# Two graph attention layers and a mixture of experts: stage ends without GpSimd's drain, one tile in four normalised on GpSimd, first comparisons two and two, the root's table a stage sooner

## The chip, the cores and the metric

The kernel runs on 1 core of one Trainium2 chip. The metric is the device time of one execution in microseconds (us). Before the change the median of 3 runs is 707.98 us (706.72 to 709.02).

## The reference

x is 4096 rows of 128 floats and adj a symmetric 4096 x 4096 matrix of 0 and 1, about one entry in a thousand set, the diagonal too. Four residual steps follow one another; `ln` subtracts a row's mean and divides by its deviation.

```
x = x + gat0(ln(x), adj)      # h = ln(x) @ W0; e = leaky(s1_i + s2_j, 0.01); att = softmax over adj > 0
                              # gat0 = h + att @ ln(x)
x = x + ln(x) @ Wf.T + bf
x = x + gat1(ln(x), adj)      # Wh = ln(x) @ W1; slope 0.2; gat1 = att @ Wh
x = x + moe(ln(x))            # 8 experts, top 2 by a gate, relu MLP 128 -> 256 -> 128, softmax of the two
```

s1 and s2 are two scalars a row (products of h with the halves of a vector a). exp(leaky(s1 + s2)) is one of two products of exponentials, according to the sign of s1 + s2, so a softmax over the neighbours needs only 0/1 masks and scaled rows.

## The kernel before, in words

x lies in SBUF as 32 tiles of 128 rows (`X`), four tiles (`SUB`) to a panel, eight panels. Four stages run one after the other: `node_stage(0)`, `attention_stage(0)`, `node_stage(1)`, `attention_stage(1)`; the last ends with the experts. Each stage is one block: five instruction lists, one an engine (TensorE = PE, VectorE = DVE, ScalarE = ACT, GpSimd = POOL, SyncE = SP), each run in its own order, held together by waits on semaphores. At the end of a block every engine drains, and all meet at a barrier (in the profile both carry line 1959) before any goes on.

`node_stage` makes the statistics of ln(x), the products with W and the vectors of exponentials. A panel is turned on PE (line 807), copied out of PSUM by ACT (line 886), multiplied with the weights on PE (line 825); ACT copies s1 and s2 (`outs`, line 844). In layer 0 the normalised rows `val` are kept as well: `add(c)` on DVE makes tiles 0 and 1 of panel c (`normalise`, line 293), `normalise_last` on ACT tiles 2 and 3 (line 860), and then DVE adds the scaled products to X (line 937). Between panels the adjacency is read in quarters of a panel's rows: POOL issues four transfers a quarter (`load_adj`, line 210) into one of two buffers `raw`, DVE turns it (`turn`, line 219), ACT makes bytes of it (`settle`, line 228). A load waits until the quarter two before has been turned (`raw_used`). In node stage 0 POOL loads the four quarters of panel 0 and two of panel 1.

A node stage ends thus: DVE scales s1 and s2 (line 995), PE spreads the maximum (line 830) and row 0 of s1 (line 836) over the partitions, DVE makes the arguments (lines 1005 to 1011), ACT copies the row (line 907), makes exponentials `BD` and `AC` (lines 909 to 911) and copies s1 for the store (line 912). Then the first comparisons, "which of s1 + s2 is above 0" for four tiles: three on DVE (`gate`, line 246), the fourth on ACT (`act_gate`, line 254). DVE last scales `BD` (line 1024; in layer 1 `VF` before it, line 1020).

`attention_stage` walks over eight panels of rows and, inside one, eight groups of columns: DVE makes two masks (lines 1197, 1202 or 1219) out of adjacency bytes and comparisons, PE multiplies them with the scaled rows `V` (line 1311). In the first panel V is made on the way (lines 1162, 1390, 1169). At the panel's end ACT reads the sums out (line 1356), POOL adds the parts (line 1506), DVE divides. In layer 0, POOL, DVE and ACT load, turn and settle the next panel's adjacency meanwhile.

ACT holds one table of functions at a time. Each node stage begins with a root of a spare value, so that the root's table is loaded then (line 868); the root proper is line 852. Exp's table comes the same way (line 855).

Of the kernel before, what the change touches and what calls it, by code (L numbers as in the profile page):

```python
# [47 lines left out]
SUB = 4  # L48
# [52 lines left out]
def gnn_moe_kernel(nc, x, adj, W0, a0, Wf, bf, W1, a1, Wg, bg, gbias, We1, be1, We2, be2, out):  # L101
# [6 lines left out]
    with ExitStack() as ctx:  # L108
# [12 lines left out]
        def stage_sem(name):  # L121
            handle = ctx2.enter_context(nc.semaphore(name))
            assert handle not in spent, name
            of_stage.append(handle)
            return handle
# [78 lines left out]
        def load_adj(pool, w, n, groups=range(GROUPS)):  # L204

            if not (isinstance(w, int) and 4 * w + n < 2):

                pool.wait_ge(raw_used, 4 * w + n - 1)
            for g in groups:
                pool.dma_start(raw[32 * g:32 * g + 32, n % 2], adj_g[w, n, g], max_dma_last_dim=4096)\  # L210
                    .then_inc(raw_ready[n % 2], 16)
# [435 lines left out]
        def node_stage(layer):  # L647
# [25 lines left out]
            if layer == 0:  # L673
                x_loaded = [stage_sem(f"{L}x_loaded{h}") for h in range(2)]
                loaded = stage_sem(L + "loaded")
                ident_ready = stage_sem(L + "ident_ready")
                weights_T = stage_sem(L + "weights_T")
                weights_in = stage_sem(L + "weights_in")
                summed_w = stage_sem(L + "summed_w")
                centred = stage_sem(L + "centred")  # L680
                centred_T = stage_sem(L + "centred_T")
                prepared = stage_sem(L + "prepared")
                kept = stage_sem(L + "kept")
                mr_ready = stage_sem(L + "mr_ready")
                val_in_act = stage_sem(L + "val_in_act")
            var_ready = [stage_sem(f"{L}var_ready{k}") for k in range(2)]
            root_ready = [stage_sem(f"{L}root_ready{k}") for k in range(2)]
            turned_done = stage_sem(L + "turned_done")
# [22 lines left out]
            chunks = [(k, c - k * ahead) for c in range(PANELS + layer * ahead) for k in range(1 + layer)  # L711
                      if 0 <= c - k * ahead < PANELS]
            step = {kc: q for q, kc in enumerate(chunks)}
            block = ctx2.enter_context(nc.Block())

            def bank_T(q):
                return PS[:, q % 2, :]
# [37 lines left out]
            @block.gpsimd  # L755
            def _(pool):
                if layer == 0:
                    nc.gpsimd.memset(val1[:, :, F], 1.0)
                    nc.gpsimd.memset(ident[:], 0.0).then_inc(ident_ready, 1)
                    pool.wait_ge(ident_ready, 1)  # L760
                    nc.gpsimd.affine_select(out=ident[:], in_=ident[:], compare_op=ALU.not_equal, fill=1.0,
                                            base=0, pattern=[[-1, P]], channel_multiplier=1).then_inc(ident_ready, 1)

                    for h in range(2):
                        pool.wait_ge(x_loaded[h], 16 * GROUPS)
                        load_adj(pool, 0, h)
                    load_adj(pool, 0, 2)
                    load_adj(pool, 0, 3)
                    load_adj(pool, 1, 0)
                    load_adj(pool, 1, 1)  # L770
                else:
                    clear_spent(pool)

                    for c in range(PANELS):

                        pool.wait_ge(turned_done, step[0, c] + 1)
                        if c == PANELS - 1:
                            pool.wait_ge(stats_read, 1)
                        nc.gpsimd.tensor_tensor(tiles(c), tiles(c), bias_row.rearrange("p (o f) -> p o f", o=1)  # L779
                                                .to_broadcast((P, SUB, F)), ALU.add).then_inc(bias_in, 1)  # L780
# [83 lines left out]
            @block.scalar  # L864
            def _(act):
                if layer == 0:
                    act.wait_ge(ident_ready, 2)
                nc.scalar.activation(spare[:, 0:1], ident[:, 0:1], ACT.Sqrt)
                if layer == 0:
                    act.wait_ge(weights_T, 1)  # L870
                    nc.scalar.copy(W_T[:, 0:2, :].rearrange("p k f -> p (k f)"), PS[:, 6, 0:2 * P])\
                        .then_inc(weights_in, 1)
                    act.wait_ge(centred_T, 1)
                    nc.scalar.copy(W_back[:, :, 0:F], PS[:, 7, 0:2 * P].rearrange("p (k f) -> p k f", k=2))
                    nc.scalar.copy(Wf_back, PS[:, 7, 2 * P:3 * P])
                    nc.scalar.copy(W_back[:, :, F:F + 2], PS[:, 6, 0:4].rearrange("p (k f) -> p k f", k=2))\
                        .then_inc(prepared, 1)
                    root(act, 0)
                for q, (k, c) in enumerate(chunks):
                    if layer == 1 and q == 1:  # L880
                        root(act, 0)
                    act.wait_ge(turned_done, q + 1)
                    if q >= 2:

                        act.wait_ge(prod_done, q - 1)
                    nc.scalar.copy(x_T[q % 2], bank_T(q)).then_inc(turned_in, 1)
                    if layer == 1 and q == len(chunks) - 1:
                        root(act, 1)
                    if q and chunks[q - 1][0] == layer:
                        outs(act, q - 1)  # L890
                    if layer == 0:
                        if c == 1:
                            normalise_last(act, 0)
                        if c:
                            normalise_last(act, c)
                        if c in (1, 3, 5):
                            settle(act, 0, c // 2)
                        if c == 2:
                            root(act, 1)
                            exp_table()  # L900
                outs(act, len(chunks) - 1)
                if layer == 0:
                    settle(act, 0, 3)
                else:
                    exp_table()
                act.wait_ge(row0_done, 1)
                nc.scalar.copy(s1_row[:, 0, :], PS[:, 7, :]).then_inc(rows_loaded[layer], 16)  # L907
                act.wait_ge(args_ready, 1)
                nc.scalar.activation(BD[:, 0, :], warg[:, 2, :], ACT.Exp).then_inc(exps_ready, 1)
                nc.scalar.activation(BD[:, 1, :], warg[:, 2, :], ACT.Exp, scale=alpha).then_inc(exps_ready, 1)  # L910
                nc.scalar.activation(AC[:], warg[:, 0:2, :], ACT.Exp).then_inc(exps_ready, 1)
                nc.scalar.copy(s1_T[0:TILES, :], PS[0:TILES, 6, 0:P]).then_inc(s1T_in, 1)

                act.wait_ge(neg_ready, 1)
                act.wait_ge(rows_loaded[layer], 16)
                act_gate(0, 0).then_inc(all_gates_last[layer], 1)

            @block.vector
            def _(dve):
                def add(c):  # L920

                    q = step[0, c]
                    if layer == 0:
                        for t in (SUB * c, SUB * c + 1):
                            last = normalise(val[:, t, :], t)
                        last.then_inc(val_in, 1)
                    dve.wait_ge(prod_done, q + 1)
                    if layer == 1:
                        dve.wait_ge(bias_in, c + 1)
                    else:  # L930

                        dve.wait_ge(s12_in, c + 1)
                        dve.wait_ge(val_in, c + 1)
                        dve.wait_ge(val_in_act, c + 1)
                    for s in range(SUB):
                        t = SUB * c + s
                        last = nc.vector.scalar_tensor_tensor(X[:, t, :], products(q)[:, s, 0:F], rstd[:, t:t + 1],
                                                              X[:, t, :], ALU.mult, ALU.add)
                    last.then_inc(x_added, 1)
# [72 lines left out]
                if layer == 0:  # L1012
                    add(PANELS - 1)

                dve.wait_ge(rows_loaded[layer], 16)
                gate(0, 0, (0, 1, 2)).then_inc(all_gates[layer], 1)
                dve.wait_ge(exps_ready, 2)
                if layer == 1:

# [2 lines left out]
                        .then_inc(factors_ready, 1)  # L1022
                    dve.wait_ge(factors_ready, 1)
                nc.vector.tensor_scalar(BD[:], BD[:], V_SCALE * LOW, None, ALU.mult)


        def attention_stage(layer):
# [31 lines left out]
            def over(eng, a, b, body):  # L1059
# [4 lines left out]
                else:  # L1064
                    for w in range(a, b):
                        body(w)
            block = ctx2.enter_context(nc.Block())

            @block.sync
            def _(sp):  # L1070
# [374 lines left out]
            def _(act):  # L1445
# [17 lines left out]
                if layer == 0:  # L1463
# [8 lines left out]
                        end_panel(act, w, True)  # L1472
                    for j in range(SUB, PANELS):
                        gate_last(act, PANELS - 1, j, False)
                    end_panel(act, PANELS - 1, False)
                else:
                    for w in range(1, PANELS):
# [507 lines left out]
```

## Time and profile before

| | us |
|---|---|
| median of 3 runs | 707.98 |
| the profiled execution's own time | 707.82 |
| its span, first to last instruction | 706.1 |
| busy: PE | 620.2 (88%) |
| busy: DVE | 572.5 (81%) |
| busy: ACT | 464.5 (66%) |
| busy: POOL | 298.3 (42%) |

Times in the rows count from the span's start. The profiled execution is 0.16 us below the median; 1.72 us of it lie outside the span. The stages in the span: node 0 from 0 to 47, attention 0 to 290, node 1 to 323, attention 1 with the experts to 706. A stage's worth is read within the stage, at what ends last before the barrier.

### The profile page before, as it was taken

The numbers are of one execution on the slowest core, as the hardware profiler recorded it, in microseconds if no ns is written. First come the engines' busy times: TensorE is split into PE (matmuls) and PEld (weight loads), VectorE is DVE, ScalarE is ACT, GpSimd is POOL, SyncE is SP. The second block draws the span as 40 slices with busy tenths as digits, with TensorE's granted clock in tenths as the row PEclk, the third lists the DMA queues.
The fourth block names the chain that finished last, engine by engine and source line by source line (L and its number), as shares of the span: only waits on it lengthen the run. The fifth ranks groups of instructions, "written<-read, shape, count | busy, mean of one in ns | idle before, by whom it ended". The sixth has DMA issues, their size and how long they took to land.

```text
span 706.1 us, 17227 instructions
## 1 busy us (share of the span) xinstructions
PE 620.2 (88%) x5932; PEld 532.2 (75%) x5932; DVE 572.5 (81%) x1434; ACT 464.5 (66%) x735; POOL 298.3 (42%) x415
## 2 busy tenths in 40 slices
PE   3628899999999999795999999989999989999980
PEld 2526788888888888694788888868787877788870
DVE  5879998988988977789987878797978887757494
ACT  2859888777786872468867575647777546565640
POOL 3312254344352310220032146565766617777771
PEclk9959999999999999897999999999999999999996
DMA  9967788989989800000060041021100216442445
GB/s 163 102 70 60 70 67 80 96 76 88 80 80 95 72 11 0 0 1 17 1 77 17 1 135 32 24 84 27 35 25 8 62 42 142 125 126 71 135 153 163
DMA packets 48947, 47.87 MB, mean 68 GB/s; under 512 B 7494, under 2 KB 42134, under 8 KB 48886
## 3 DMA queue, kind: packets, MB, share of 16 engines
q0 software_dynamic: 22464, 25.08, 31.4%
q1 hardware_dynamic: 25270, 20.44, 12.2%
q10 hardware_dynamic: 1152, 1.57, 0.9%
q8 instruction: 35, 0.57, 0.3%
q14 instruction: 26, 0.20, 0.1%
HBM read 84.74 MB, written 12.66 MB: 138 GB/s over the span
## 4 chain that ended last, share of the span: by engine, by line
PE 44%; issue 4%; POOL 2%; ACT 2%; DVE 1%; DMA 1%; POOLq 0%; DVEq 0%; ACTq 0%
PE PS L1311 31%; PE PS L1724 5%; PE PS L1750 4%; POOL ys L1666 2%; PE PS L1693 1%; PE PS L1718 1%; PE PS L1744 1%; PE PS L1338 1%; ACT work L254 1%; DVE X L1906 1%; DMA V<-ys 1%; PE PS L492 0%; DMA ys<-work,mask 0%; PE PS L506 0%; ACT work L1356 0%
## 5 line engine op out<-in xcount | busy, mean ns | idle before, releaser
L1311 PE MATMUL PS<-V,work 128*128 128x258 f16 x4048 | 458.4, 275 | 33.4 <-DVE work L1202 17.2
L1311 PEld LDWEIGHTS PS<-V,work 128*128 128x128 fp8e4 x4048 | 394.0, 98 | 96.0 <-issue 40.9
L254 ACT ACTIVATE work<-s_row,s_big 128x512 uint8<-128x512 f32 (+1 forms) x268 | 211.7, 862 | 77.4 <-DVE work L1197 70.8
L1197 DVE TENSOR_TENSOR work<-mask,work 128x512 uint32<-128x512 uint32 x128 | 94.8, 740 | 58.8 <-PE PS L1311 46.1
L246 DVE TENSOR_SCALAR work<-s_row,neg_s 128x512 uint8<-128x512 f32 (+1 forms) x244 | 141.0, 580 | 0.5 <-ACT s_row L907 0.5
L210 POOL DMA_DIRECT2D raw<-in_adj x128 | 70.7, 557 | 120.3 <-DVE turned L219 101.5
L1219 DVE TENSOR_TENSOR work<-mask,work 128x512 uint32<-128x512 uint32 x126 | 93.4, 741 | 0.1
L582 POOL DMA_INDIRECT xs<-mask x56 | 62.4, 1115 | 33.1 <-issue 16.6
L1356 ACT ACTIVATE work<-PS,AC 128x258 f32<-128x258 f32 x128 | 51.9, 475 | 36.7 <-PE PS L1311 32.9
L1506 POOL TENSOR_TENSOR work<-work 128x258 f32<-128x258 f32 x56 | 44.4, 803 | 71.9 <-ACT work L1356 68.5
L228 ACT ACTIVATE mask<-turned 128x2048 uint16 (+2 forms) x36 | 61.6, 1714 | 8.2 <-DVE turned L219 8.2
L1843 DVE SCALAR_TENSOR_TENSOR mask<-PS,mask 128x512 f16<-128x512 f32 x52 | 34.9, 688 | 26.9 <-ACT mask L1796 26.5
L1750 PE MATMUL PS<-mask 128*128 (+1 forms) x612 | 48.4, 220 | 0.0
L1796 ACT ACTIVATE mask<-PS 128x512 f16<-128x512 f32 x52 | 30.8, 596 | 19.5 <-PE PS L1724 14.5
L1750 PEld LDWEIGHTS PS<-mask 128*128 128x128 f16 x612 | 39.9, 97 | 4.4 <-issue 0.2
L219 DVE STREAM_TRANSPOSE turned<-raw 128x1024 uint32<-128x1024 uint32 x32 | 39.6, 1238 | 1.4 <-ACT mask L228 0.9
L1666 POOL DMA_INDIRECT ys<-mask x36 | 34.8, 967 | 11.0 <-issue 10.7
L1724 PE MATMUL PS<-s_row,mask 128*128 128x128 f16 x420 | 37.3, 224 | 0.9 <-ACT s_row L1789 0.8
L1666 POOL DMA_INDIRECT ys<-work,mask x34 | 33.3, 980 | 10.4 <-issue 10.1
L1724 PEld LDWEIGHTS PS<-s_row,mask 128*128 x420 | 28.6, 97 | 7.9 <-issue 1.8
L1390 ACT ACTIVATE V<-work 128x516 f16<-128x516 f32 x32 | 19.7, 638 | 11.5 <-DVE work L1162 11.5
L779 POOL TENSOR_TENSOR X<-X,raw 128x512 f32<-128x512 f32 x8 | 8.7, 1088 | 41.6 <-PE PS L807 41.6
(211 smaller groups left out, 583.2 us busy)
## 6 DMA issues: line engine op xcount, KB each, us to landing
raw<-in_adj POOLq DMA_DIRECT2D x128, 128.0 KB, 6.2
mask<-xs SPq DMA_DIRECT2D x70, 64.5 KB, 1.9
s_row<-s_rows SPq DMA_DIRECT2D x14, 256.0 KB, 3.3
V<-ys SPq DMA_DIRECT2D x7, 512.0 KB, 4.9
X<-in_x SPq DMA_DIRECT2D x8, 256.0 KB, 5.3
mask<-in_L_ffn_W SPq DMA_DIRECT2D x2, 1024.0 KB
out_x<-X ACTq DMA_DIRECT2D x24, 64.0 KB
xs<-raw SPq DMA_DIRECT2D x2, 516.0 KB
```

The lines of the kernel that those rows point to most:

```text
L210: pool.dma_start(raw[32 * g:32 * g + 32, n % 2], adj_g[w, n, g], max_dma_last_dim=4096)\
L228: part = nc.scalar.mul(mask[:, w, panels.start:panels.stop, 4 * P * n:4 * P * n + 4 * P].bitcast(U16), turned[:].rearrange("p c i -> p (c ...
L246: last = nc.vector.tensor_scalar(gate8[j % 2][:, :, s], s1_row[:, w % 2, :], neg_s2[:, SUB * j + s:SUB * j + s + 1], float(ONE_BYTE), ALU. ...
L254: last = nc.scalar.activation(gate8[j % 2][:, :, s], s1_row[:, w % 2, :], ACT.Relu, scale=BIG, bias=s2_big[:, SUB * j + s:SUB * j + s + 1])
L582: nc.gpsimd.indirect_dma_start(out=xs[:, :], out_offset=bass.IndirectOffsetOnAxis(ap=slots[:, v, n:n + 1], axis=0), in_=xrow[:, v % ROWS_K ...
L1197: nc.vector.tensor_tensor(m1, adj_w, gate8[j % 2].rearrange("p i s -> p (i s)").bitcast(U32), ALU.bitwise_and).then_inc(m1_ready, 1)
L1219: nc.vector.tensor_tensor(m2, adj_w, m1, ALU.bitwise_xor).then_inc(masks_ready, 1)
L1311: last = nc.tensor.matmul(acc(ib, m), lhs[:, s, ib * P:ib * P + P], V[m][:, SUB * j + s, :], start=(j == 0 and s == 0), stop=(j == PANELS ...
L1356: last = nc.scalar.activation(scaled[ib % 2][:, m, :], acc(ib, m), ACT.Identity, scale=AC[:, m, bass.ds(w * SUB + ib, 1)])
L1666: nc.gpsimd.indirect_dma_start(out=ys[:, :], out_offset=bass.IndirectOffsetOnAxis(ap=row_to[:, SUB * g + s:SUB * g + s + 1], axis=0), in_= ...
L1724: last = nc.tensor.matmul(PS[:, bank, s * P:s * P + P], W1_p[:, w_part, bass.ds(at_cols[g][s] + b * P, P)], xT[g % 2][:, x_part, s * P:s * ...
L1750: last = nc.tensor.matmul(PS[:, bank, s * F:s * F + F], hid[u % 2][:, h_part, b, s * P:s * P + P], W2_p[:, w_part, cols], start=False, sto ...
```

## The change

It does four things. Both kinds of stage open their block with `no_gpsimd_drain=True`, so that POOL goes to the barrier without its drain. In node stage 0 POOL normalises the first tile of each panel, its queue interleaved with three of the six loads; DVE keeps the second tile and waits for POOL's by a new semaphore. The first comparisons are two on DVE and two on ACT, in both layers; at the same place ACT's copy of the row goes behind the two exponentials of BD, and DVE scales BD (and VF) ahead of its comparisons. The root's table of node stage 1 is loaded in the last panel of attention 0, in front of ACT's readout of the sums.

```diff
@@ both stages
-            block = ctx2.enter_context(nc.Block())
+            block = ctx2.enter_context(nc.Block(no_gpsimd_drain=True))
@@ node stage, POOL, layer 0
-                    load_adj(pool, 0, 2)
-                    load_adj(pool, 0, 3)
-                    load_adj(pool, 1, 0)
+                    for c in range(PANELS):
+                        pool.wait_ge(mr_ready, 1 + c // SUB)
+                        t = SUB * c
+                        nc.gpsimd.tensor_scalar(val[:, t, :], X[:, t, :], mean[:, t:t + 1], rstd[:, t:t + 1],
+                                                ALU.subtract, ALU.mult).then_inc(val_in_pool, 1)
+                        if c in (1, 3, 5):
+                            load_adj(pool, (c + 3) // 8, (c + 3) // 2 % 4)
                     load_adj(pool, 1, 1)
@@ node stage, ACT
-                nc.scalar.activation(spare[:, 0:1], ident[:, 0:1], ACT.Sqrt)
-                if layer == 0:
+                    nc.scalar.activation(spare[:, 0:1], ident[:, 0:1], ACT.Sqrt)
...
-                act.wait_ge(row0_done, 1)
-                nc.scalar.copy(s1_row[:, 0, :], PS[:, 7, :]).then_inc(rows_loaded[layer], 16)
                 act.wait_ge(args_ready, 1)
                 nc.scalar.activation(BD[:, 0, :], warg[:, 2, :], ACT.Exp).then_inc(exps_ready, 1)
                 nc.scalar.activation(BD[:, 1, :], warg[:, 2, :], ACT.Exp, scale=alpha).then_inc(exps_ready, 1)
+                act.wait_ge(row0_done, 1)
+                nc.scalar.copy(s1_row[:, 0, :], PS[:, 7, :]).then_inc(rows_loaded[layer], 16)
...
-                act_gate(0, 0).then_inc(all_gates_last[layer], 1)
+                act_gate(0, 0, (2, 3)).then_inc(all_gates_last[layer], 1)
@@ node stage, DVE
-                        for t in (SUB * c, SUB * c + 1):
-                            last = normalise(val[:, t, :], t)
-                        last.then_inc(val_in, 1)
+                        normalise(val[:, SUB * c + 1, :], SUB * c + 1).then_inc(val_in, 1)
+                        dve.wait_ge(val_in_pool, c + 1)
...
-                dve.wait_ge(rows_loaded[layer], 16)
-                gate(0, 0, (0, 1, 2)).then_inc(all_gates[layer], 1)
...
                 nc.vector.tensor_scalar(BD[:], BD[:], V_SCALE * LOW, None, ALU.mult)
+                dve.wait_ge(rows_loaded[layer], 16)
+                gate(0, 0, (0, 1)).then_inc(all_gates[layer], 1)
@@ attention stage, ACT, layer 0, last panel
+                    nc.scalar.activation(smax[:, 0:1], ident[:, 0:1], ACT.Sqrt)
                     end_panel(act, PANELS - 1, False)
```

## Rows read from the trace of the kernel before

**Rows 1.** The page's chain that ended last: share of the span by engine.

```profile
PE 44%; issue 4%; POOL 2%; ACT 2%; DVE 1%; DMA 1%; POOLq 0%; DVEq 0%; ACTq 0%
```

**Rows 2.** Line 1959, end of node 0: engine, op, count, ns min/median/max, start us.

```profile
L1959 POOLq DRAIN  x1: 8631/8631/8631, 38.3 to 38.3; - x1
...
L1959 ACTq DRAIN  x1: 1214/1214/1214, 42.4 to 42.4; - x1
L1959 DVEq DRAIN  x1: 1526/1526/1526, 42.6 to 42.6; - x1
```

**Rows 3.** Line 1959 at the ends of attention 0, node 1 and attention 1.

```profile
L1959 DVEq DRAIN  x1: 369/369/369, 289.6 to 289.6; - x1
...
L1959 DVEq DRAIN  x1: 216/216/216, 322.3 to 322.3; - x1
...
L1959 POOLq DRAIN  x1: 9927/9927/9927, 685.3 to 685.3; - x1
```

**Rows 4.** Timeline, end of node 0: start, us, instruction, idle before and its releaser.

```profile
41.74 0.58 ACT L907 COPY s_row<-PS 128x512 f32<-128x512 f32 x1 [2.89 <-PE PS L836]
...
42.76 0.86 ACT L254 ACTIVATE work<-s_row,s_big 128x512 uint8<-128x512 f32 x1
...
47.35 1.30 DVE L1162 TENSOR_TENSOR work<-V,BD 128x516 f32<-128x516 f32 x2 [3.23 <-PEq L1959]
```

**Rows 5.** Timeline, middle of node 0.

```profile
26.75 2.15 POOL L210 DMA_DIRECT2D raw<-in_adj  x4 [4.93 <-DVE turned L219]
...
31.24 0.57 DVE L293 TENSOR_SCALAR V<-X,mean,rstd 128x128 f32<-128x128 f32 x2
...
34.44 1.13 DVE L937 SCALAR_TENSOR_TENSOR X<-PS,rstd,X 128x128 f32<-128x128 f32 x4 [0.80 <-ACT S L844]
```

**Rows 6.** Groups by form, 14 to 47 us: busy, mean ns, idle before, releasers.

```profile
L210 POOL DMA_DIRECT2D raw<-in_adj x20 | 10.7, 545 | 17.8 <-DVE turned L219 14.9 <-DMA X<-in_x 3.0
...
L937 DVE SCALAR_TENSOR_TENSOR X<-PS,rstd,X 128x128 f32<-128x128 f32 x32 | 9.0, 345 | 2.3 <-ACT S L844 1.0 <-DVE V L293 1.0 <-ACT V L860 0.2
...
L293 DVE TENSOR_SCALAR V<-X,mean,rstd 128x128 f32<-128x128 f32 x16 | 4.6, 332 | 0.0
```

**Rows 7.** Groups by form of POOL over the whole span.

```profile
L1424 POOL CAST raw<-turned 128x128 f16<-128x128 f32 x1 | 0.6, 612 | 0.1
...
L1426 POOL CAST raw<-ident 128x128 f16<-128x128 f32 x1 | 0.4, 372 | 0.0
```

**Rows 8.** Timeline, start of node 1.

```profile
290.20 1.28 ACT L868 ACT_TABLE_LOAD   x1 [2.75 <-PEq L1959]
...
291.06 2.13 POOL L779 TENSOR_TENSOR X<-X,raw 128x512 f32<-128x512 f32 x2 [29.60 <-PE PS L807]
...
292.14 1.12 DVE L275 TENSOR_TENSOR work<-stats 128x32 f32<-128x32 f32 x1
...
293.19 0.20 DVE L276 TENSOR_TENSOR work<-stats 128x32 f32<-128x32 f32 x1
...
294.18 0.23 ACT L852 ACTIVATE work<-work 128x32 f32<-128x32 f32 x1 [2.02 <-DVE work L280]
...
295.28 1.07 DVE L289 TENSOR_SCALAR work<-work 128x32 f32<-128x32 f32 x1
```

**Rows 9.** Timeline, end of node 1.

```profile
320.25 0.18 DVE L1011 TENSOR_SCALAR work<-work 128x32 f32<-128x32 f32 x1
320.27 0.58 ACT L907 COPY s_row<-PS 128x512 f32<-128x512 f32 x1 [0.21 <-PE PS L836]
...
321.29 0.86 ACT L254 ACTIVATE work<-s_row,s_big 128x512 uint8<-128x512 f32 x1
...
322.93 1.30 DVE L1162 TENSOR_TENSOR work<-V,raw 128x516 f32<-128x516 f32 x2 [0.40 <-PEq L1959]
```

**Rows 10.** Timeline of ACT, end of attention 0.

```profile
273.35 1.58 ACT L254 ACTIVATE work<-s_row,s_big 128x512 uint8<-128x512 f32 x2 [1.45 <-DVE work L1197]
283.89 2.24 ACT L1356 ACTIVATE work<-PS,AC 128x258 f32<-128x258 f32 x5 [8.96 <-PE PS L1311]
```

More of the change, by code:

```diff
@@ L685, in node_stage @@
                 val_in_act = stage_sem(L + "val_in_act")
+                val_in_pool = stage_sem(L + "val_in_pool")
             var_ready = [stage_sem(f"{L}var_ready{k}") for k in range(2)]
@@ L1066, in over @@
                         body(w)
-            block = ctx2.enter_context(nc.Block())
+            block = ctx2.enter_context(nc.Block(no_gpsimd_drain=True))
             @block.sync
```

## The prediction

> **What bounds the kernel now.** I read the chain that ended last first [rows 1]: PE has 44% of it, the long mask products of both attention stages and the experts, which no edit touches. So the change can pay only where stages meet, and there I read line 1959, the drains and the barrier, and then the timeline on both sides.
>
> At the end of node 0 the reader is to see one engine late: POOL's drain begins at 38.3 us and lasts 8.63, to 46.93, while ACT's drain ends at 43.6 and DVE's at 44.1 [rows 2]. The next stage's first instruction, line 1162, starts at 47.35 with 3.23 us of idle time before it [rows 4]. So 2.8 us pass in which POOL alone is late, its own last instruction being done; the drain begins just as the four transfers of its last load are issued, so I take it to wait for their landing. The next stage has no use for that quarter until panel 0 is well under way.
>
> At the other ends POOL's drain is not last: attention 0 and node 1 end with DVE's (289.6 + 0.37; 322.3 + 0.22), and at the kernel's end POOL's is over at 695.2, 10.9 us before the span ends [rows 3].
>
> **The change part by part.** *The drain.* It is worth something at node 0 alone; elsewhere 0, as another engine ends last. At node 0 the barrier then follows whichever engine is late next. Barrier to line 1162 took 47.35 - 46.93 = 0.42 us, and 322.93 - 322.52 = 0.41 at node 1 [rows 2 to 4, 9]. What I need is the new end of DVE and of ACT.
>
> *Two comparisons on each.* DVE had ended at 44.1 with three. ACT: the copy of the row starts at 41.74, after 2.89 us of waiting for PE; the one comparison starts at 42.76 [rows 4]. The 1.02 us between are the copy (0.58) and four small instructions, so (1.02 - 0.58) / 4 = 0.11 each. Two of them, BD's exponentials, now run ahead of the copy in ACT's idle time: the comparisons start at 42.54. Two cost 1.58 [rows 10]. ACT would end at 44.12; DVE, one comparison lighter, ends earlier. ACT is late next.
>
> *One tile in four on POOL.* DVE loses 8 of 16 normalisations at 4.6 / 16 = 0.29 us, 2.3 us in all [rows 6]. Six lie ahead of the scaling of s1 and s2 that releases PE's row and so ACT's copy: 1.7 us at most. Not all of it comes through: in this stretch DVE waited 1.0 us for ACT's copy of s1 and s2, 0.80 of it in one place [rows 5, 6]. ACT does that copy behind the settling of the quarter that DVE turns, so that it moves only as far as the turn moves. Ahead of the second turn two normalisations are gone: 0.6 us, and that is what I take. Bounds: 0 and 1.7. POOL's own price isn't in the trace; the nearest rows are its casts of the same 128x128 tile, 0.37 and 0.61 us [rows 7]; I take 0.4. It is hidden: the tile of panel 4, behind the load issued from 26.75 to 28.90 [rows 5], would be ready at about 29.3 (29.5 at 0.61), and DVE came to that panel at 31.24. Two POOL tiles lie ahead of each of three loads, but the loads wait for a turn anyway (17.8 us of idle time before them [rows 6]), so POOL's transfers go out when they did. The wait that DVE gets stands in front of line 937; behind it are the next turn and with it the next load, ACT's settling and PE's later panels, which (d) prices. With 0.6 ACT ends at 43.52 and line 1162 starts at 43.94: **3.4 us sooner**.
>
> *The same exchange at node 1 costs.* There ACT didn't wait (0.21 us [rows 9]). Exponentials can't start before the arguments, 320.25 + 0.18 = 320.43; two at 0.11 put the copy at about 320.70 instead of 320.27 (with 0.05 for the semaphore). The comparisons start 0.43 - 0.22 later than 321.29, at 321.50, and end 1.58 later, at 323.08. Before, DVE's drain ended last, at 322.52 [rows 3]. So the stage ends 0.56 later: **+0.56 us**. DVE's lighter share is no help; ACT is the one that ends last. ACT's copy of s1 goes 0.2 later too, and SP's store behind it; row 1, which is read back from it, is wanted only at the end of panel 0.
>
> *The root's table.* Its load, 1.28 us at 290.20, leaves the start of node 1 [rows 8]. In attention 0 it lies in front of a wait of 8.96 us for PE [rows 10]; were that cover gone, it would cost 1.28. At node 1 the root ran at 294.18 after 2.02 us of idle waiting for DVE's statistics, so the load was hidden. Bounds: 0 and 1.3 gained. A little may come through: panel 0's products run sooner, so panel 2 is turned sooner, and POOL's addition for it blocks DVE less: line 289 took 1.07 us there. I take **-0.25 us**.
>
> Sum: -3.41 + 0.56 - 0.25 = -3.1. The profiled execution took 707.82 us, 0.16 under the median: 707.82 - 3.1 = **704.7 us**. What starts sooner stays sooner: no transfer of the next stage is wanted at once.
>
> **The rivals.** *(a) POOL blocks DVE.* Line 275 on DVE, two SBUF inputs, took 1.12 us beside POOL's line 779 (1.07 each), where the next alike took 0.20 [rows 8]. In node 0 POOL's tiles of panels 2 and 3 fall behind the second half's load, just where DVE makes its small statistics and a normalisation; two blocks of up to 0.61 [rows 7] turn the 0.6 gained into 0.6 lost. Line 1162 at 45.2, total -2.2 + 0.3: 705.9, with 706.1 if the 0.25 goes too. Were all eight to hit, 8 x 0.61 - 2.3 = 2.6 lost: line 1162 at 47.1, total 0, 707.9. Against it: most POOL tiles fall beside turns and instructions with a source in PSUM.
>
> The Trainium skill ("SBUF — State Buffer", Who interferes with whom) says that a DVE instruction with two SBUF inputs, or in a two-port mode, and a GpSimd instruction that reads SBUF shut each other out for a whole instruction; the trace agrees, with 1.12 us against 0.20.
>
> *(b) The wait stays.* Something else in the barrier or at the start of attention 0 wants the transfers: line 1162 at 47.35 as before, node 1 +0.3: 708.1. For it: that the drain waits for landing is inferred from its length. Against it: nothing in attention 0's first instructions reads `raw`.
>
> *(c) The table is loaded again* in front of node 1's root, where it would stand on DVE's path: +1.28 + 0.25 on the forecast, 706.2. For it: the two lie in different blocks.
>
> *(d) Slower: POOL's queue becomes the bound.* Tiles of panels 4 and 6 stand behind loads that wait for a turn. A load's four issues take 4 x 0.535 = 2.14 us [rows 6]. With everything 0.6 sooner, tile 4 is due at 30.6 and ready at 28.9 if POOL takes 0.61: 1.7 us of slack. To be slower by 0.3% the forecast must lose 5.2 us: 2.6 at each of two places beyond the slack, so POOL 4.3 us later at each, which is an issue of 1.6 us instead of 0.535, or a tile of 5 us. At 5 us an added tile it gives about 711. The casts speak against it.
>
> **How the numbers follow.** This kernel's measurement tells 0.3% from no change: faster is below 705.9 us, slower above 710.1. Forecast 0.60: node 0 gains 2.8 to 4.5 (0 to 1.7 through), node 1 costs 0.56 less 0 to 1.3, so 702.6 to 705.6; nearly all faster. (a) 0.19, about 706, a third of it faster. (b) 0.09, same. (c) 0.07, a third faster. (d) 0.05, slower. Faster 0.59 + 0.06 + 0.02 = 0.67; slower 0.05; same 0.28. Range 702.8 to 706.6: (b), (d) and the worse part of (a) lie above it.
>
> **What would show it.** Right: no POOL drain at line 1959; at the end of node 0 ACT's drain ends last, about 43.5; line 1162 near 43.9; the second turn about 0.6 sooner; at node 1 ACT's second comparison ends near 323.1 less the shift, and line 1162 starts 0.3 later in the stage; table load inside ACT's wait at the end of attention 0 and none at line 852. Wrong: line 293 or lines 274 to 290 in node 0 much longer than before (a); line 1162 still at 47 (b); a table load before the root (c); DVE waiting for POOL at line 937 (d). A gain far from 3 us with all of these right would mean that the attention stage gives it back.

## The result, and the profile after

The changed kernel took 703.99 us (median of 6, 702.4 to 704.8) against 708.37 us (6 runs, 706.72 to 710.22) for the kernel before on the same chip: ratio 0.9934, 95% interval [0.9914, 0.9954], which is 4.7 us (3.3 to 6.1). The forecast was 704.7 us, 3.1 us less than the profiled execution before, a ratio of 0.9956: the gain is half as large again as the forecast, whose ratio lies just outside the interval. The profiled execution took 702.61 us with a span of 700.9 (before 707.82 and 706.1).

The page of the kernel after, with its part on busy time and the chain that ended last. PE's share of the chain has gone from 44 to 45%, POOL's from 2 to 1 [rows 1].

```profile
PE 619.0 (88%) x5932; PEld 531.5 (76%) x5932; DVE 568.1 (81%) x1424; ACT 466.4 (67%) x737; POOL 304.6 (43%) x423
...
PE 45%; issue 3%; ACT 2%; DVE 2%; DMA 1%; POOL 1%; DVEq 0%; ACTq 0%; POOLq 0%
```

The drains at the end of node 0 (line 1964 is line 1959 of before; ns, then start). There is none of POOL's. DVE is done at 42.8 and ACT at 42.95, the last; before it was POOL's at 46.93 [rows 2].

```profile
L1964 DVEq DRAIN  x1: 1561/1561/1561, 41.2 to 41.2; - x1
L1964 ACTq DRAIN  x1: 1348/1348/1348, 41.6 to 41.6; - x1
```

The timeline of the same stretch (start, us, instruction, idle before). POOL still issues its last load, at 36.73, but nobody waits for it. The order on ACT is the new one, with the exponential ahead of the copy of the row and two comparisons behind it, and attention 0's first product (line 1165, was 1162) starts at 43.38, not 47.35 [rows 4]. Its idle time before is 0.67 us, not 3.23.

```profile
36.73 2.19 POOL L210 DMA_DIRECT2D raw<-in_adj  x4 [1.71 <-DVE turned L219]
...
40.21 0.23 ACT L911 ACTIVATE BD<-work 128x32 f32<-128x32 f32 x1 [1.83 <-DVE work L1014]
40.57 0.59 ACT L914 COPY s_row<-PS 128x512 f32<-128x512 f32 x1
41.35 1.57 ACT L254 ACTIVATE work<-s_row,s_big 128x512 uint8<-128x512 f32 x2
...
43.38 1.30 DVE L1165 TENSOR_TENSOR work<-V,BD 128x516 f32<-128x516 f32 x2 [0.67 <-PEq L1964]
```

The end of node 1. Before, DVE's drain ended last, at 322.52 [rows 3]; now ACT's does, 0.8 us behind DVE's.

```profile
L1964 DVEq DRAIN  x1: 940/940/940, 317.2 to 317.2; - x1
L1964 ACTq DRAIN  x1: 1672/1672/1672, 317.3 to 317.3; - x1
```

Where the 5.2 us of the two spans lie, by the starts of the same instructions in both traces. This table is called the ledger below; "scaling of s" is line 995, where DVE scales s1 and s2.

| stretch | before | after | difference | forecast |
|---|---|---|---|---|
| start to the first statistics of X (X has landed) | 7.86 | 7.60 | -0.26 | 0 |
| from there to the first product of attention 0 | 39.49 | 35.78 | -3.71 | -3.41 |
| attention 0, to the first statistics of node 1 | 242.88 | 242.95 | +0.07 | 0 |
| node 1, to its scaling of s | 27.96 | 27.73 | -0.23 | -0.25 |
| from there to the first product of attention 1 | 4.74 | 5.32 | +0.58 | +0.56 |
| attention 1 to the end of the span | 383.17 | 381.52 | -1.65 | 0 |

The rows of node 0 and node 1 fit the forecast, almost too well; the last row is in none of its terms. The experiments ask whether each row has the cause that was given for it.

### The profile page after: what moved, and what is told of

It is laid out like the page before. It is cut to its first block, busy times and chain, and to the rows that moved or that the text cites. A ratio compares the mean times of both kernels' runs of the same rounds, so it can differ in the third digit from the quotient of the medians.

```text
span 700.9 us, 17238 instructions
## 1 busy us (share of the span) xinstructions
PE 619.0 (88%) x5932; PEld 531.5 (76%) x5932; DVE 568.1 (81%) x1424; ACT 466.4 (67%) x737; POOL 304.6 (43%) x423
## 3 DMA queue, kind: packets, MB, share of 16 engines
q10 hardware_dynamic: 1152, 1.57, 0.8%
## 4 chain that ended last, share of the span: by engine, by line
PE 45%; issue 3%; ACT 2%; DVE 2%; DMA 1%; POOL 1%; DVEq 0%; ACTq 0%; POOLq 0%
PE PS L1314 31%; PE PS L1729 5%; PE PS L1755 5%; PE PS L1723 1%; PE PS L1698 1%; POOL ys L1671 1%; PE PS L1749 1%; PE PS L1341 1%; ACT work L254 1%; DVE X L1911 1%; DMA V<-ys 1%; ACT turned L473 0%; PE PS L492 0%; DMA ys<-work,mask 0%; PE PS L506 0%
## 5 line engine op out<-in xcount | busy, mean ns | idle before, releaser
L246 DVE TENSOR_SCALAR work<-s_row,neg_s 128x512 uint8<-128x512 f32 (+1 forms) x242 | 137.9, 571 | 0.0
L1749 PE MATMUL PS<-raw,mask 128*128 128x128 f16 x102 | 22.3, 219 | 3.2 <-DVE mask L1848 1.9
```

The costliest lines, as they stand in the source:

```text
L246: last = nc.vector.tensor_scalar(gate8[j % 2][:, :, s], s1_row[:, w % 2, :], neg_s2[:, SUB * j + s:SUB * j + s + 1], float(ONE_BYTE), ALU. ...
```

## The experiments

One table for all, read from their traces as above. "X" is the time at which X has landed; "row" is the length of PE's eight products that make the row of s, just ahead of ACT's copy; "clock" is the granted clock in four microseconds of attention 1's panel work (468 to 472 us where attention 1 begins late, 464.5 to 468.5 where it begins early).

| kernel | median us | ratio and 95% interval | X | row | first product of attention 0 | node 1 to its scaling | then to attention 1 | attention 1 to the end | clock |
|---|---|---|---|---|---|---|---|---|---|
| before | 708.37 | | 7.86 | 1.92 | 47.35 | 27.96 | 4.74 | 383.17 | 0.61 |
| after | 703.99 | 0.9934 [0.9914, 0.9954] | 7.60 | 1.61 | 43.38 | 27.73 | 5.32 | 381.52 | 1.00 |
| e1, no drain alone | 704.21 | 0.9951 [0.9937, 0.9964] | 7.60 | 1.06 | 43.57 | 27.69 | 4.80 | 382.40 | 1.00 |
| e2, all but the drain | 708.99 | 1.0011 [1.0001, 1.0021] | 7.49 | 1.92 | 47.84 | 27.73 | 5.27 | 383.78 | 0.64 |
| e3, last load later | 704.11 | 0.9950 [0.9934, 0.9967] | 7.56 | 1.06 | 43.73 | 27.76 | 4.73 | 382.82 | 1.00 |
| e4, node 1 as before | 702.58 | 0.9927 [0.9914, 0.9940] | 7.92 | 1.06 | 43.15 | 27.44 | 4.80 | 382.24 | 1.00 |
| e5, no tile on POOL | 705.45 | 0.9954 [0.9937, 0.9972] | 7.60 | 1.92 | 44.09 | 27.63 | 5.32 | 382.28 | 1.00 |
| e6, POOL's tiles twice | 703.42 | 0.9926 [0.9909, 0.9944] | 7.40 | 1.06 | 43.90 | 27.73 | 5.32 | 381.77 | 1.00 |
| e7, table in node 1 | 703.40 | 0.9933 [0.9914, 0.9953] | 7.47 | 1.06 | 43.67 | 27.83 | 5.32 | 382.21 | 1.00 |
| e8, node 0 held | 706.79 | 0.9970 [0.9959, 0.9981] | 7.54 | 1.92 | 46.95 | 27.73 | 4.80 | 382.96 | 0.57 |

The before of e1 to e4 took 708.04 us on their chip, that of e5 to e8 708.6.

**e1: the drain alone.** The kernel before, with this one argument in both stages:

```
-            block = ctx2.enter_context(nc.Block())
+            block = ctx2.enter_context(nc.Block(no_gpsimd_drain=True))
```

> The kernel before with the drain's removal alone. Theory 1 (a stage ends with its latest engine; at the end of node 0 that was POOL, draining until 46.93 us, and next DVE, until 44.1): line 1162 of attention 0 starts at 44.1 + 0.42 = 44.5 us instead of 47.35, node 1 as before, so 2.8 us less, a ratio of 0.996; the rest of the change's gain at node 0 (43.38 there) is the tiles on POOL. Rival (the tiles on POOL and the exchange of comparisons make the gain, the drain is only along): no change, ratio 1.000. Beside it: in the profile of before PE's clock fell in the sixth panel of attention 1 (a mean of 0.61 from 468 to 472 us) and in that of after it did not, which is 1.5 us; if that is chance, each of these runs shows it or not whatever its edit.

Measured: 3.5 us by the ratio (2.5 to 4.5; the 2.8 that the drain was given lies inside), and in the trace the first product starts 3.78 us sooner. The drains of its node 0 say where more than 2.8 comes from:

```profile
L1959 ACTq DRAIN  x1: 1229/1229/1229, 40.5 to 40.5; - x1
L1959 DVEq DRAIN  x1: 2191/2191/2191, 40.9 to 40.9; - x1
```

```profile
37.73 0.21 DVE L995 TENSOR_TENSOR S<-S,rstd 128x64 f32<-128x64 f32 x1
...
38.23 0.49 PE L830 MATMUL PS<-ident,smax 128*128 128x128 f32 x2 [0.97 <-DVE smax L998]
...
38.66 1.06 PE L836 MATMUL PS<-ident,S 128*128 128x128 f32 x8
...
39.81 0.59 ACT L907 COPY s_row<-PS 128x512 f32<-128x512 f32 x1 [0.54 <-PE PS L836]
...
41.72 1.29 DVE L246 TENSOR_SCALAR work<-s_row,neg_s 128x512 uint8<-128x512 f32 x3
```

DVE, with its three comparisons, is the next late engine, as forecast, but it is done at 43.09 and not at 44.1 as in the kernel before [rows 2]. In the kernel before the same lines are:

```profile
38.45 0.21 DVE L995 TENSOR_TENSOR S<-S,rstd 128x64 f32<-128x64 f32 x1
...
38.94 0.79 PE L830 MATMUL PS<-ident,smax 128*128 128x128 f32 x2 [2.10 <-DVE smax L998]
...
42.74 1.30 DVE L246 TENSOR_SCALAR work<-s_row,neg_s 128x512 uint8<-128x512 f32 x3
```

DVE's comparisons begin 1.02 us sooner in e1: X landed 0.26 us sooner in this execution, from there to the scaling of s it took 0.46 us less, and PE spread the maximum, for which DVE waits, in 0.49 us instead of 0.79. That PE also made the row in 1.06 us instead of 1.92 brought DVE nothing: ACT's copy of the row was over at 40.40, 1.3 us before the comparisons. The stretch from 39 to 41 us has the granted clock (third from the end, ahead of the share of the DMA and GB/s) at 0.91 in e1:

```profile
39.00:41.00 2.00, 0.71 (x7) 0.52 (x5) 1.62 (x9) 1.46 (x7) 0.00 (x0) 0.91 0.96 77
```

and at 0.50, the lower of PE's two levels, in the kernel before:

```profile
39.00:41.00 2.00, 2.00 (x9) 1.94 (x10) 1.22 (x7) 0.00 (x0) 0.15 (x1) 0.50 1.05 90
```

While POOL's drain ended at 46.93, such differences between executions made none at the end of node 0; without it they come through. Where the 0.46 us come from was not tried.

**e2: everything but the drain.** The kernel after, with the plain `nc.Block()` in both stages.

> The changed kernel with POOL's drain put back in both kinds of stage. Theory 1: POOL's last load is issued from 36.7 us as in the changed kernel, 0.3 sooner than before, so the drain ends near 46.6 and the first product of attention 0 (line 1162 before, 1165 after) starts near 47.0 instead of 43.4: all that the tiles on POOL win is lost in the wait, and node 1 costs its 0.35. Against the kernel before: 0.0 us, ratio 1.000. Rival (tiles and comparisons make the gain): line at 44.5 or sooner, ratio 0.995.

Measured: nothing is left of the gain, and 0.8 us (0.1 to 1.5) is lost. The trace has +0.5 us for the two comparisons at node 1 (4.74 to 5.27) and +0.5 at node 0, where the first product starts at 47.84, not near 47.0 as expected: the load that was to be issued sooner began at 37.16 us, after 37.01 in the kernel before. At the end of node 0 ACT and DVE are done by 44 us and POOL's drain is back, ending at 47.48:

```profile
L1964 POOLq DRAIN  x1: 8976/8976/8976, 38.5 to 38.5; - x1
L1964 DVEq DRAIN  x1: 1191/1191/1191, 42.1 to 42.1; - x1
L1964 ACTq DRAIN  x1: 1336/1336/1336, 42.6 to 42.6; - x1
```

So at node 0 the other edits can be worth something only once the drain is gone.

**e3: the drain kept, the transfer moved.** The forecast inferred from its length alone that the drain waits for the last load to land. Here the kernel before keeps its drains, but POOL issues that load as its first act of attention 0:

```
                     load_adj(pool, 1, 0)
-                    load_adj(pool, 1, 1)
...
+                if layer == 0:
+                    load_adj(pool, 1, 1)
                 for c in range(PANELS):
```

> The kernel before, drain kept, but the sixth adjacency load (the last of POOL's queue in node 0) is issued as POOL's first work in attention 0 instead. Theory 1 with a drain that waits for POOL's transfers to land: the drain now starts near 33.5 us, ends with the landing of the fifth load, about 41 to 42, and DVE ends the stage: line 1162 at 44.5, 2.8 us less, ratio 0.996. The turn of that quarter (57 us before) still finds it loaded. Rival (a drain behind transfers has a length of its own, 8.6 us, whatever is in flight): the drain ends at 42.2 us; the same time, told apart only by the drain's end. Second rival (the drain ends when POOL's engine has been quiet, transfers or not): it ends near 35.

Measured: 3.5 us, the same as without the drain. POOL's drain still takes 9.4 us, but it begins at 32.5, behind the load before, and ends at 41.9, ahead of DVE's at 43.37:

```profile
L1960 POOLq DRAIN  x1: 9407/9407/9407, 32.5 to 32.5; - x1
L1960 ACTq DRAIN  x1: 1212/1212/1212, 40.7 to 40.7; - x1
L1960 DVEq DRAIN  x1: 2174/2174/2174, 41.2 to 41.2; - x1
```

The drain moved by the place of the load and by nothing else, so it is a load that makes it late. Whether it waits for the landing or has a length of its own behind any load, its end could not tell here: 41 to 42 us was expected of the one, 42.2 of the other. The landings can. This is the last of the four transfers of the load ahead of the drain, with the us from its issue to its landing, in the kernel before, in e2 and in e3:

```profile
raw<-in_adj POOLq DMA_DIRECT2D x1, 128.0 KB, 7.3
raw<-in_adj POOLq DMA_DIRECT2D x1, 128.0 KB, 7.6
raw<-in_adj POOLq DMA_DIRECT2D x1, 128.0 KB, 8.3
```

They were issued at 38.61, 38.81 and 32.79 us and so landed at 45.9, 46.4 and 41.1. The drains end at 46.93, 47.48 and 41.9, some 1 us behind that each time, while their lengths go from 8.6 to 9.4. So it is the landing that the drain waits for; and attention 0 does not want that quarter early, since its issue begins at 46.85 us here instead of 37.01, without a loss.

**e4: node 1 as before.** The kernel after, but in the second node stage ACT copies the row first, DVE compares three and ACT one, as in the kernel before:

```
-                act_gate(0, 0, (2, 3)).then_inc(all_gates_last[layer], 1)
+                act_gate(0, 0, (2, 3) if layer == 0 else (3,)).then_inc(all_gates_last[layer], 1)
...
+                if layer == 1:
+                    dve.wait_ge(rows_loaded[layer], 16)
+                    gate(0, 0, (0, 1, 2)).then_inc(all_gates[layer], 1)
```

> The changed kernel with layer 1's stage end as before (copy of the row first, three comparisons on DVE and one on ACT, BD scaled last); layer 0 keeps the change. Theory: the two comparisons on ACT end node 1 0.58 us later than before, which hides 0.23 of the earlier table: from the scaling of s1 and s2 to the first product of attention 1 it takes 5.32 us in the changed kernel and 4.74 before; here 4.74 again, and the whole is 0.6 us faster than the changed kernel, ratio to before about 0.9925 if the changed kernel's is 0.9934. Rival (comparisons on ACT are no loss, since DVE's exponentials are scaled sooner): no difference from the changed kernel, 5.3 us in this stretch.

Measured: from the scaling of s to attention 1 it takes 4.80 us, not 5.32, so the +0.56 us of the forecast is real and the exchange on ACT is its cause. e4 takes back the order and the second comparison together; by the traces, counted from the scaling of s, ACT's comparisons begin at 3.29 us in the kernel after and at 3.10 in e4, and last 1.57 us against 0.86, so most of it is the second comparison. DVE's drain ends last again:

```profile
L1972 ACTq DRAIN  x1: 1229/1229/1229, 316.3 to 316.3; - x1
L1972 DVEq DRAIN  x1: 210/210/210, 317.7 to 317.7; - x1
```

Its median, 702.58 us, is the lowest of all that ran. It beats the kernel before; the 0.5 us by the ratios against the changed kernel is less than the intervals of the two can tell, and rests on the trace.

**e5: no tile on POOL.** The kernel after, with DVE normalising both tiles of each pair and POOL only loading.

```
-                        normalise(val[:, SUB * c + 1, :], SUB * c + 1).then_inc(val_in, 1)
-                        dve.wait_ge(val_in_pool, c + 1)
+                        for t in (SUB * c, SUB * c + 1):
+                            last = normalise(val[:, t, :], t)
+                        last.then_inc(val_in, 1)
```

> The changed kernel, but DVE normalises tiles 0 and 1 again and POOL only loads. The prediction's term: 0.6 us come through to the end of node 0, so the first product of attention 0 starts at 44.0 instead of 43.4 and the whole is 0.6 us slower than the changed kernel (ratio to before 0.9942 if the changed kernel's is 0.9934). Rival, from the run with the drain's removal alone, which ended node 0 at the same time as the changed kernel with DVE normalising all: the tiles on POOL win 0.2 us or less, since line 937's group waits for ACT or for DVE's own single tile anyway; then no difference.

Measured: ratio 0.9954 against 0.9934, with intervals that overlap, so the time alone settles nothing. In the traces attention 0 begins 0.7 us later than in the kernel after, but not because of the tiles: X lands at 7.60 us in both, and DVE scales s 30.38 us behind that here and 30.34 there. The 0.7 us comes behind the scaling, on PE, whose clock is at its lower level here (0.50 from 36 to 41 us). In e5:

```profile
38.47 0.79 PE L831 MATMUL PS<-ident,smax 128*128 128x128 f32 x2 [1.55 <-DVE smax L998]
...
39.27 1.92 PE L837 MATMUL PS<-ident,S 128*128 128x128 f32 x8
...
41.27 0.59 ACT L910 COPY s_row<-PS 128x512 f32<-128x512 f32 x1 [0.38 <-PE PS L837]
```

and in the kernel after:

```profile
38.43 0.49 PE L835 MATMUL PS<-ident,smax 128*128 128x128 f32 x2 [2.43 <-DVE smax L1001]
38.87 1.61 PE L841 MATMUL PS<-ident,S 128*128 128x128 f32 x8
```

Here ACT, the last engine, waits for the row, so that its length counts. The rival's 0.2 us or less is what the trace shows. The groups by form, 14 to 44 us, of the kernel after:

```profile
L940 DVE SCALAR_TENSOR_TENSOR X<-PS,rstd,X 128x128 f32<-128x128 f32 x32 | 9.0, 344 | 3.1 <-ACT S L849 1.7 <-DVE V L293 0.9 <-PE PS L830 0.2
...
L771 POOL TENSOR_SCALAR V<-X,mean,rstd 128x128 f32<-128x128 f32 x8 | 6.3, 790 | 2.2 <-DVE work L970 2.1
...
L293 DVE TENSOR_SCALAR V<-X,mean,rstd 128x128 f32<-128x128 f32 x8 | 2.8, 345 | 0.0
```

and the same lines of e5:

```profile
L937 DVE SCALAR_TENSOR_TENSOR X<-PS,rstd,X 128x128 f32<-128x128 f32 x32 | 9.0, 344 | 1.7 <-DVE V L293 1.0 <-ACT S L845 0.5 <-PE PS L826 0.2
...
L293 DVE TENSOR_SCALAR V<-X,mean,rstd 128x128 f32<-128x128 f32 x16 | 4.6, 332 | 0.0
```

DVE gives up 4.6 - 2.8 = 1.8 us of work and waits 3.1 - 1.7 = 1.4 us more at line 940, 1.2 of it for ACT's copy of s: the work left, and a wait for ACT came in its place.

**e6: each tile on POOL twice.** The kernel after, with every tile of POOL's computed a second time into scratch.

```
-                        nc.gpsimd.tensor_scalar(val[:, t, :], X[:, t, :], mean[:, t:t + 1], rstd[:, t:t + 1],
-                                                ALU.subtract, ALU.mult).then_inc(val_in_pool, 1)
+                        for dst in (V[0][:, t, 0:2 * F].bitcast(F32), val[:, t, :]):
+                            last = nc.gpsimd.tensor_scalar(dst, X[:, t, :], mean[:, t:t + 1], rstd[:, t:t + 1],
+                                                           ALU.subtract, ALU.mult)
+                        last.then_inc(val_in_pool, 1)
```

> The changed kernel, but POOL does each of its eight tiles twice (once into an unused place), 0.79 us more each by the changed kernel's trace. Theory (POOL's tiles are hidden behind its loads and beside instructions that don't want the shared port): the sixth panel's tile is 1.6 later, due 3 us later, so no more than 0.3 us slower. Rival (a) of the prediction (POOL blocks DVE for a whole instruction): DVE's normalisations and small statistics of the second half, which took 0.41 instead of 0.31 us and 0.32 instead of 0.17 in the changed kernel, are hit twice as often: 0.5 to 1.2 us slower. Rival (d) (POOL's queue): 1.6 us a load, 3 us slower or more.

Measured: 3.1 us of POOL work at each of four places, where the kernel after has 1.6, moves the first product from 43.38 to 43.90, and the time by nothing that the intervals can tell (0.9926 against 0.9934). The fourth turn waits 1.00 us for its load (0.46 in the kernel after). That load is issued right behind the tiles, at 26.25 us, as early as in the kernel after (26.26), but lands at 35.7 and not at 35.1. In e2, with the tiles made once, it landed at 35.5, so the tiles are not shown to be the cause. The rows of e6:

```profile
23.02 3.15 POOL L772 TENSOR_SCALAR V<-X,mean,rstd 128x128 f32<-128x128 f32 x4
...
26.25 2.22 POOL L210 DMA_DIRECT2D raw<-in_adj  x4
...
35.83 1.25 DVE L219 STREAM_TRANSPOSE turned<-raw 128x1024 uint32<-128x1024 uint32 x1 [1.00 <-DMA raw<-in_adj]
```

So rival (d), 3 us or more, is dead: POOL's queue holds twice the tiles at a loss of tenths. From X's landing to the scaling of s it takes 31.18 us, 0.84 more than in the kernel after and 0.3 more than in e2 and e7 (30.88), all three with the tiles made once. Rival (a) is dead as well: DVE's normalisation takes 373 ns in the mean here and 492 at most, 345 in the kernel after and 332 in e5 without tiles, so 0.3 us over eight with POOL's work doubled and 0.1 as it is.

```profile
L293 DVE TENSOR_SCALAR V<-X,mean,rstd 128x128 f32<-128x128 f32 x8 | 3.0, 373 | 0.0
```

**e7: the table in node 1.** The kernel after, with the load of the root's table put back to the start of each node stage and taken out of attention 0.

```
-                    nc.scalar.activation(spare[:, 0:1], ident[:, 0:1], ACT.Sqrt)
+                nc.scalar.activation(spare[:, 0:1], ident[:, 0:1], ACT.Sqrt)
+                if layer == 0:
...
-                    nc.scalar.activation(smax[:, 0:1], ident[:, 0:1], ACT.Sqrt)
```

> The changed kernel with the root's table loaded at the start of node 1 again. Theory: the load stands in front of panel 0's copy only, the root still waits for DVE's statistics; from the first statistics to the scaling of s1 and s2 node 1 took 27.96 us before and 27.73 in the changed kernel, so 0.23 us slower than the changed kernel (0.25 was predicted). Rival: that 0.23 is PE's clock at the stage's start, which differs from run to run, and the table is worth nothing: the stretch takes 27.7 to 28.0 whatever the edit.

Measured: the same time, 0.9933. From node 1's first statistics to its scaling it takes 27.83 us; the other changed kernels take 27.44 to 27.73, and e1 and e3, which load the table in node 1 as well, 27.69 and 27.76. The load stands in ACT's wait here, as it did in attention 0:

```profile
286.60 1.28 ACT L873 ACT_TABLE_LOAD   x1 [2.82 <-PEq L1963]
...
290.53 0.23 ACT L857 ACTIVATE work<-work 128x32 f32<-128x32 f32 x1 [1.97 <-DVE work L280]
```

The root waits 1.97 us for DVE's statistics although the table is loaded in front of it. The six kernels that load it in attention 0 (the kernel after, e2, e4, e5, e6, e8) have a mean of 27.67 us, the four that load it in node 1 (the kernel before, e1, e3, e7) 27.81: 0.1 us, less than the six differ among themselves. So the table is not shown to bring more than that, and the -0.23 us of the ledger is not the table's.

**e8: node 0 held back.** The last row of the ledger, 1.65 us in attention 1, where no edit touches the work. There the profile of before shows PE's granted clock falling in a panel, that of after doesn't. That could be an accident of two executions, or hang on when the stage begins. So e8 is e4 with five needless comparisons on ACT ahead of node 0's barrier:

```
+                if layer == 0:
+                    for t in range(5):
+                        nc.scalar.activation(V[0][:, t, 0:2 * F].bitcast(U8), s1_row[:, 0, :], ACT.Relu, scale=BIG,
+                                             bias=s2_big[:, t:t + 1])
```

> The changed kernel with layer 1's comparisons as before, and node 0 held up for about 3.6 us by five more comparisons on ACT ahead of the barrier, whose results nobody reads. So far PE's clock fell in the sixth panel of attention 1 in both profiles in which attention 0 began after 47 us, and in none of the four in which it began before 44; it costs 1.5 us. Theory 1 (what starts sooner stays sooner, no more and no less; the fall is chance): 3.6 us more than without the hold, 0.9977 of before, whether or not the profile shows the fall. Rival (the fall hangs on when the attention stages begin, so sooner gains 1.5 us on top): 5.1 us more, a ratio of 1.000, and the profile shows the fall.

Measured: the first product of attention 0 starts 3.80 us later than in e4, and the ratios differ by 0.0043, 3.0 us (1.8 to 4.2). So the timed runs speak for theory 1: its 0.9977 lies in the interval, and the rival's 1.000 and 5.1 us do not. Yet the profile shows the clock's fall, as the rival had it, and the profiled spans differ by 4.8 us (705.4 and 700.6). Stretches of e8 in attention 1 (busy time of PE, PEld, DVE, ACT and POOL with counts, granted clock, share of the DMA, GB/s):

```profile
464.00:468.00 4.00, 1.84 (x18) 1.42 (x16) 4.00 (x8) 1.48 (x2) 3.50 (x4) 1.00 0.15 50
468.00:472.00 4.00, 4.00 (x23) 2.91 (x22) 3.96 (x14) 1.68 (x4) 1.09 (x2) 0.57 0.40 118
```

The same two stretches of the kernel before:

```profile
464.00:468.00 4.00, 1.84 (x18) 1.42 (x16) 4.00 (x8) 1.02 (x2) 3.50 (x4) 1.00 0.10 33
468.00:472.00 4.00, 4.00 (x24) 2.95 (x25) 3.97 (x13) 1.68 (x4) 1.55 (x2) 0.61 0.33 98
```

and of the kernel after, 3.5 us sooner as its attention 1 begins sooner:

```profile
460.50:464.50 4.00, 1.92 (x18) 1.49 (x16) 4.00 (x8) 1.08 (x2) 3.53 (x3) 1.00 0.10 33
464.50:468.50 4.00, 3.99 (x36) 3.32 (x35) 3.97 (x15) 2.21 (x4) 2.44 (x3) 1.00 0.17 45
```

In all three PE first stands idle for some 2 us of the four. Then its clock is 1.00 and it gets through 36 matmuls, or its clock is 0.57 to 0.61 in the mean, most of the time at the lower of its two levels (0.50), and it gets through 23 or 24. All three kernels whose attention 0 begins at 46.95 us or later show the fall (before, e2, e8), and none of the seven that begin by 44.1. From attention 1's start to the end the three take 383.30 us in the mean, the seven 382.18. So the fall goes with the late start in all ten profiles and is no accident of one execution; why is open. Its price is not settled: the means differ by 1.1 us, but the seven alone range from 381.52 to 382.82, and the timed runs of e8 show no more than the hold.

## Why the prediction was right, by its steps

**The drain** was the right place with the right mechanism: it waits for the landing of a transfer that nobody wants yet (e3), nothing is gained without its removal (e2), and its removal alone brings 3.5 of the 4.7 us (e1). The size came out low: 2.8 us forecast, 3.5 measured, with 2.8 inside the interval. The term took DVE's end in the profile of before, 44.1, for the time at which the stage could end; in e1 DVE's comparisons began 1.02 us sooner, for the three reasons given there. An end that another engine hides is one sample of something that varies; of it the forecast had a single one.

**Two comparisons each** was right at both ends: ACT is last at node 0 (42.95, forecast 43.52), and the cost at node 1 is 0.58 us in the trace of after and 0.52 against e4 (forecast 0.56). At node 0 it did something that the forecast did not count. By the prediction ACT would end at 44.12 where DVE had ended at 44.1, so that the exchange alone gained nothing there. From the scaling of s to the first product e1 and e3, with three comparisons and one, take 5.84 and 5.76 us; e4, e6 and e7, with two and two and the row in the same 1.06 us, take 5.31 to 5.32. That is some 0.5 us, of which the one normalisation fewer that DVE makes in this stretch may be a part; the two were not tried apart.

**The tile on POOL** was mis-sized. The forecast had 0.6 us come through at the second turn. From X's landing to that turn it takes 17.13 us in the kernel after, but 17.52, 17.27, 17.53 and 17.61 in the other kernels with the same tiles (e2, e4, e7, e8), and 17.36, 17.42, 17.24 and 17.31 without (before, e1, e3, e5): in the mean 17.41 with and 17.33 without. Nothing came through there, and nothing by the scaling of s: from X's landing to it the same kernels take 30.47 us in the mean with the tiles and 30.38 without. The wait for ACT's copy of s, which the prediction named as what might eat the 1.7 us, ate nearly all of it. POOL's price was off as well, 0.79 us a tile where 0.4 was taken from the casts [rows 7], and it was hidden, as forecast.

On this the Trainium skill ("SBUF — State Buffer", Who interferes with whom) goes further than the traces here: a DVE instruction in a two-port mode, `tensor_scalar` among the ones that can run so, would, when its operands meet the conditions, be blocked for the whole of a GpSimd instruction issued ahead of it. In the kernel after, line 293 began at 21.84 while POOL's tile ran from 21.62 to 22.41, and it took 0.41 us, done before POOL's tile was:

```profile
21.62 1.58 POOL L771 TENSOR_SCALAR V<-X,mean,rstd 128x128 f32<-128x128 f32 x2
21.84 0.41 DVE L293 TENSOR_SCALAR V<-X,mean,rstd 128x128 f32<-128x128 f32 x1
```

So by the trace this instruction wasn't shut out; whether it ran in such a mode the trace doesn't show. What rows 8 show is a form with two inputs.

**The table** moved as forecast (1.28 us inside ACT's wait of 7.43 for PE at the end of attention 0, none at node 1), and rival (c) is refuted by that:

```profile
270.98 1.28 ACT L1479 ACT_TABLE_LOAD   x1
...
279.90 3.56 ACT L1359 ACTIVATE work<-PS,AC 128x258 f32<-128x258 f32 x8 [7.43 <-PE PS L1314]
```

Its -0.25 us matched the ledger by luck: against the kernel before, e1, e3 and e7, which load the table in node 1, are 0.13 to 0.27 us shorter in this stretch too. What differs is the stage's start, where PE's granted clock is 0.50 from 292 to 298 us in the profile of before, and in that of after 0.50 to 0.56 from 288 to 292 and 1.00 from there; that this is the cause was not tried.

**What starts sooner stays sooner** held in attention 0 (+0.07 us) and was an understatement in attention 1, where 1.65 us came on top in the profile; the fall of the clock there may be up to 1.1 of it, by the means of the ten profiles. So the time came out right with the drain's mechanism and the cost at node 1 sound, but not by all the terms. The 0.85 us of the tile and the table did not come. In their place came an earlier end of node 0 in this execution (X 0.26 us sooner), the exchange at node 0, and the 1.65 us of attention 1, none of them in the sum; that node 0 comes within 0.3 us of its forecast and node 1 within 0.02 is luck as far as the tile and the table go. The rivals: (a) and (d) fell with e6, (b) with the start of line 1165, (c) by the trace.

## What to carry to other kernels

At the end of a stage, set the drains of all engines side by side: where one is late behind a transfer that the next stage doesn't need yet, either drop the wait or issue the transfer behind the barrier; both gave the same 3.5 us here. Work taken off an engine is worth only what its next wait leaves of it, so look for that wait in the line's group before counting the work. And a difference of two traces that equals the forecast has not shown its cause: undo that edit alone.

## What the runs showed of the hardware

- A GpSimd drain at a block's end lasts 8.6 to 9.4 us behind the loads of node 0, whichever of them is the last, and ends some 1 us behind the landing of that load's last transfer (before, e2, e3). Not all of a drain is told by that: at the end of attention 0 it took 5.17 us in the kernel before, from 260.6 to 265.8, and POOL had issued its last load there by 239.4 and ended its last addition at 261.5. What it waited for is open.
- PE's granted clock fell behind an idle time of 2 us in attention 1 in three of ten profiles, all of them of kernels that reach it late (a mean of 0.57 to 0.64 in the four microseconds behind it), and stayed at 1.00 in the seven others.
- A `tensor_scalar` of 128x128 f32 with two per-partition operands took 0.79 us on POOL and 0.33 on DVE; POOL's casts of the same size had taken 0.37 and 0.61.
